# The mixer of an S4, Mamba and FFN tower: head products in their own unit, scans in two halves, norm sums two units at a time

## What was changed

- Head products of unit u are made in unit u, behind the projection of the next x; D*x is added at the end of VectorE's unit. Before, both were one unit later.
- The four scans of the next unit are made two ahead of the convolution and two at the end. Its decays are asked for one unit earlier.
- The sums of squares of two units go into one PSUM tile (rows 0, 32, 64, 96; four products of 129 columns). Root, table loads and reciprocal (129 columns) come once for two units; the result goes to DRAM and is broadcast to 128 partitions by DMA.
- The output projection of the batch before is made one tile at a time in groups 3 to 6. Before, it was two tiles each in groups 2 and 3. Buffers of gated outputs: 8 (before 4); residual and its load go by tiles.
- B is held compactly, and the C times B product reads 32 rows of it. The last token's dt is loaded by DMA in each batch.
- In SP's list the next batch's xn and the decays come first in a unit.

```diff
@@ SyncE
+            decays(1, 0, 1, 1)
...
+            def broadcast_rs(b, k):
+                count = 8 * b + (2 * k + 1)
+                sp.wait_ge(normed, count)
+                sp.wait_ge(rs_done, count)
+                sp.dma_start(scratch["rs"], sd[0:P:32, :]).then_inc(rs_out, 16)
+                sp.wait_ge(rs_out, 64 * b + 16 * (k + 1))
+                rows = scratch["rs"].rearrange("(e h) n -> h e n", h=2)
+                sp.dma_start(rs[:, :, 0:L1], rows[0].partition_broadcast(P)).then_inc(rs_in, 16)
+                sp.dma_start(rs[:, :, L1:L], rows[1][:, 1:L1].partition_broadcast(P)).then_inc(rs_in, 16)
...
+                    if g == GROUPS - 1 and not last(b):
+                        sp.wait_ge(tile_full, Mamba.base(b, g - 1) + Mamba.z(b, g - 1) + 2)
+                        sp.dma_start(xn[:, :, :, :], scratch["xn"][b + 1]).then_inc(xn_in, 16)
+                    if not (last(b) and g >= GROUPS - 2):
+                        sp.wait_ge(heads_done, u + 1)
+                        if g < GROUPS - 2:
+                            decays(u + 2, b, g + 2, g % 2)
+                        else:
+                            decays(u + 2, b + 1, g + 2 - GROUPS, g % 2)
+                    if Mamba.sums(b, g):
+                        broadcast_rs(b, Mamba.duo(0, g))
@@ TensorE
-            def norm(tile, q, n):
-                pe.wait_ge(sq_summed, n + 1)
+            def norm(tile, q, w, count):
+                pe.wait_ge(sq_summed, 2 * w + 2)
                 pe.wait_ge(tile_free, tile - PB + 1)
-                nc.tensor.matmul(pi[q][:, 0:L], ones_g[:, :], sq[:, 0, :], start=True, stop=True).then_inc(tile_full, 1)
+                for e in range(2):
+                    for h in range(2):
+                        rows = slice(32 * (2 * e + h), 32 * (2 * e + h) + 32)
+                        ins = nc.tensor.matmul(pi[q][rows, 0:L1], ones_g[:, :], sq[:, e, P * h:P * h + L1],
+                                               start=True, stop=True)
+                ins.then_inc(tile_full, count)
...
-                        nc.tensor.matmul(pg[:, 0:L], bz[:, g // 4, g % 4, 0:P], cs[:, g // 4, :], start=True, stop=True)
+                        of = slice(SD * (g % 4), SD * (g % 4) + SD)
+                        nc.tensor.matmul(pg[:, 0:L], bs[of, g // 4, 0:P], cs[of, g // 4, :],
+                                         start=True, stop=True, tile_position=(SD * (g % 4), 0))
...
                     if g == GROUPS - 1:
-                        previous()
                         sums()
                         if not last(b):
                             pe.wait_ge(xn_in, 16 * (b + 2))
-                            project_bc(tile + 1, q + 1)
+                            project_bc(tile + 2, q + 2, 0)
+                        heads(u, g % 2)
+                        if not last(b):
+                            project_bc(tile + 2, q + 2, 1)
                             project_x(tile + x, q + x, 0)
                             project_z(tile + z, q + z, 0)
                     else:
                         project_x(tile + x, q + x, g + 1)
                         sums()
-                        previous()
+                        heads(u, g % 2)
                         project_z(tile + z, q + z, g + 1)
-                        if Mamba.out_half(b, g) is not None:
-                            out_project(tile + Mamba.OUT, q + Mamba.OUT, b - 1, Mamba.out_half(b, g))
+                        if Mamba.out_tile(b, g) is not None:
+                            out_project(tile + Mamba.out(b, g), (q + Mamba.out(b, g)) % PB, b - 1, Mamba.out_tile(b, g))
@@ VectorE
                     tokens(u, g % 2, b, g)
                     weigh(u, g % 2)
                     tile, nt = Mamba.base(b, g), Mamba.norm(b, g)
+                    follows, count = not (last(b) and g == GROUPS - 1), 16 * (4 * b + (g + 1) // 2 + 1)
+                    if follows:
+                        scan(u + 1, (g + 1) % 2, count, 0, 2)
                     if g < GROUPS - 1:
                         convolve(Mamba.pair(b, g + 1), (g + 1) % 2, 2 * (g + 1), tile)
-                    if not (static(b) and b == 0 and g == 0):
-                        output(u - 1, (g - 1) % 4, (g - 1) % 8)
-                    if not Mamba.starts(b, g):
-                        invert(u - 2, tile + nt)
-                    if g == GROUPS - 1 and not last(b):
+                    elif not last(b):
...
+                    if Mamba.sums(b, g):
+                        invert(Mamba.duo(b, g), tile + nt)
                     if g == 0:
                         tail_weights(b)
-                    if not (last(b) and g == GROUPS - 1):
-                        scan(u + 1, (g + 1) % 2, 16 * (4 * b + (g + 1) // 2 + 1))
+                    output(u, g % 8, g % 8)
+                    if follows:
+                        scan(u + 1, (g + 1) % 2, count, 2, GH)
@@ placement
+    def sums(b, g):
+        return g % 2 == 1 and not (static(b) and b == 0 and g == 1)
+    def settles(b, g):
+        return g % 2 == 0 and not (static(b) and b == 0 and g < 4)
+    def out_tile(b, g):
+        return g - 3 if 3 <= g <= 6 and not (static(b) and b == 0) else None
```

More of the change, by code:

```diff
@@ L740, in norm, with tiles, duo, out @@
         return 0 if g == GROUPS - 1 else 2
-    OUT = 5
     @staticmethod
-    def out_half(b, g):
-        return g - 2 if g in (2, 3) and not (static(b) and b == 0) else None
+    def tiles(g):
+        return 2 if g == GROUPS - 1 else 1
+    @staticmethod
+    def duo(b, g):
+        return 4 * b + (g - 3) // 2
+    @staticmethod
+    def out(b, g):
+        return 5 if g % 2 else 4
+    @staticmethod
+    def out_tile(b, g):
+        return g - 3 if 3 <= g <= 6 and not (static(b) and b == 0) else None
+    @staticmethod
+    def splits(b, g):
+        if g == GROUPS - 1:
+            return 8 * b
+        return 8 * (b - 1) + 2 + 2 * g if g < 3 and not (static(b) and b == 0) else None
     @staticmethod
@@ L796, in mamba_phase @@
         small_in, consts, setup = sem("small_in"), sem("consts"), sem("setup")
-        xn_in, h_in, h1_out = sem("xn_in"), sem("h_in"), sem("h1_out")
+        xn_in = sem("xn_in")
+        h_in, h1_out = ([sem(f"{x}{i}") for i in range(2)] for x in ("h_in", "h1_out"))
         ident_there = sem("ident_there")
@@ L838, in _, with load_h, store_h1, load_tail @@
             decays(0, 0, 0, 0)
[L840 to L848, removed]
+            decays(1, 0, 1, 1)
+            def load_h(b, j):
+                if not (static(b) and b == 0 and j < 2):
+                    sp.wait_ge(h1_done, 4 * b + j - 1)
+                sp.dma_start(hb[:, j % 2, :], scratch["h"][b][:, j, :]).then_inc(h_in[j % 2], 16)
+            def store_h1(b, j):
+                sp.wait_ge(h1_done, 4 * b + j + 1)
+                sp.dma_start(scratch["h1"][b][:, j, :], h1[:, j % 2, :]).then_inc(h1_out[j % 2], 16)
+            def load_tail(b):
+                if not (static(b) and b == 0):
+                    sp.wait_ge(tailw_done, 2 * b)
+                sp.dma_start(tail_dt[:, :], scratch["dt_tail"].rearrange("b h o -> b (h o)")[b].partition_broadcast(P)
+                             ).then_inc(tail_in, 16)
+            load_tail(0)
             def piece(b, j):
@@ L872, in batch @@
                             load_h(b - 1, 0)
[L873 to L877, removed]
-                    if g == GROUPS - 1 and not last(b):
-                        sp.wait_ge(tile_full, Mamba.base(b, g - 1) + Mamba.z(b, g - 1) + 2)
-                        sp.dma_start(xn[:, :, :, :], scratch["xn"][b + 1]).then_inc(xn_in, 16)
-                    if not (last(b) and g == GROUPS - 1):
-                        if not (static(b) and b == 0 and g == 0):
[L884 to L888, removed]
+                            load_h(b - 1, 1)
+                    if g == 1 and not (static(b) and b == 0):
+                        store_piece(b - 1, 2)
+                    if 4 <= g <= 7 and not (static(b) and b == 0):
+                        store_h1(b - 1, g - 4)
+                        if g < 6:
+                            load_h(b - 1, g - 2)
+                    if g == 2 and not last(b):
+                        load_tail(b + 1)
                     if g in store_at:
[L890 to L893, removed]
+                        store_piece(b, store_at[g])
+                    for j in load_at.get(g, ()):
+                        load_piece(b, j)
             batches(sp, batch)
[L896 to L901, removed]
+            store_piece(NB - 1, 2)
+            broadcast_rs(NB, -1)
+            load_h(NB - 1, 0)
+            load_h(NB - 1, 1)
+            for j in range(KT):
+                store_h1(NB - 1, j)
+                if j < 2:
+                    load_h(NB - 1, j + 2)
+            for j in range(2):
+                sp.wait_ge(h1_out[j], 16 * 2 * NB)
             for j in range(3):
@@ L1004, in sums @@
                     def sums():
-                        if not Mamba.starts(b, g):
```

(103 more changed lines are left out.)

193 lines of the change are left out of this document (86 added, 107 removed).

## The program it belongs to

```python
h = _L0_tok_ref(x, ...)                       # S4 kernel, (16, 256, 512)
h = concat([cls_tok, h], axis=1)              # (16, 257, 512)
h = h + _L0_attn_ref(_layernorm(h), ...)      # the mixer, where the change acts
h = h + _L0_ffn_ref(_layernorm(h), ...)

# _L0_attn_ref, 32 heads of 64, 8 groups, state 32
zxbcdt = (hidden_states @ W_in + b_in) * mup_vector
z, xBC, dt = ...
xBC = silu(conv(xBC, kernel 4) + conv_b)      # x, B, C
dt = softplus(dt + dt_bias)
a  = exp(dt * -exp(A_log))
states = associative_scan(a, dt * x * B)
y  = einsum(states, C) + D_param * x
y  = y * silu(z)
var = mean(y*y) in each of 8 groups of 256 channels
y  = y * rsqrt(var + EPS) * norm_w
return y @ W_out + b_out
```

## Baseline

| what | value |
|---|---|
| median time | 3428.8 us |
| profiled execution: time, span | 3425.89 us, 3424.3 us |
| granted TensorE clock, mean over the span | 0.96 |
| TensorE matmul, VectorE, ScalarE, GpSimd busy | 85%, 63%, 47%, 31% |
| 1300 to 1440 us (mixer): TensorE, VectorE, ScalarE, GpSimd busy | 123.28, 116.48, 93.00, 65.53 of 140 us; clock 0.98 |
| VectorE, D*x added to the head products (L1260), two a unit | 475 ns each |
| ScalarE, table loads around the square root (L1098, L1102), one each a unit | 1283 ns each |
| transposes of two units in a row, with no output projection between them | start at 1300.54 and 1309.47 us |
| ScalarE silu of x (L1060), one a unit | 626 ns |
| median time to landing of a unit's decays | 4.3 us |

### Profiler output for the unedited kernel

How to read it: one execution, slowest core, us unless ns; L and a number is a source line. 1 busy time by engine, 2 the same in 40 slices (tenths; PEclk the granted TensorE clock), 3 DMA queues, 4 the chain that set the end, 5 groups by cost and what they waited for, 6 DMA issues and landing times. The chain is left out here.

```text
span 3424.3 us, 65006 instructions
## 1 busy us (share of the span) xinstructions
PE 2903.3 (85%) x24200; PEld 2432.8 (71%) x24200; DVE 2152.8 (63%) x3306; ACT 1598.0 (47%) x2771; POOL 1068.8 (31%) x1247
## 2 busy tenths in 40 slices
PE   0665568898889888988898889967999999999999
PEld 0664447777667766776677667744888888888888
DVE  7875769887888788878887888845322322322331
ACT  2114547665666566656665666635222322322321
POOL 3552224454445444544454445431001000000100
PEclk9999779999999999999999999978999999999999
DMA  2048522232222222322232222222000000000000
GB/s 57 0 61 227 171 79 87 90 100 72 75 91 100 72 75 91 99 72 75 90 100 72 75 91 100 81 97 90 14 24 16 13 14 26 13 14 26 14 13 13
DMA packets 86302, 230.26 MB, mean 67 GB/s; under 512 B 10400, under 2 KB 28320, under 8 KB 85792
## 3 DMA queue, kind: packets, MB, share of 16 engines
q1 hardware_dynamic: 83744, 217.92, 20.5%
q10 hardware_dynamic: 2304, 8.42, 0.6%
HBM read 179.25 MB, written 47.06 MB: 66 GB/s over the span
## 5 line engine op out<-in xcount | busy, mean ns | idle before, releaser
L911 PE MATMUL m_pi<-m_xn,w_hi 128*128 128x257 f16 x4608 | 798.9, 278 | 51.8 <-ACT m_acc L1047 33.3
L911 PE MATMUL m_pi<-m_xn,w_lo 128*128 128x257 f16 x2304 | 636.1, 276 | 0.0
L911 PEld LDWEIGHTS m_pi<-m_xn,w_hi 128*128 128x128 f16 x4608 | 444.5, 99 | 143.6 <-ACT m_acc L1047 42.0
L1209 DVE SCALAR_TENSOR_TENSOR m_acc<-m_xb,m_cw,m_acc 128x257 f32<-128x257 f32 x960 | 437.9, 525 | 98.3 <-ACT m_acc L1047 98.2
L1227 DVE TENSOR_TENSOR_SCAN m_dec<-m_dec,m_ident 128x386 f32<-128x386 f32 x512 | 444.7, 931 | 62.2 <-DMA m_dec<-scratch_a 61.2
L1648 ACT ACTIVATE f_sg<-f_pg,ws_ug 128x257 f32<-128x257 f32 x256 | 122.1, 477 | 733.1 <-PE f_pg L1563 733.0
L1700 DVE SCALAR_TENSOR_TENSOR f_mid<-f_pu,ws_ug,f_sg 128x257 f32<-128x257 f32 x256 | 124.3, 486 | 443.1 <-PE f_pu L1563 443.1
L1563 PE MATMUL f_pg<-f_x,ug_hi 128*128 128x257 f16 x2048 | 357.9, 275 | 16.9 <-issue 9.9
L1563 PE MATMUL f_pu<-f_x,ug_hi 128*128 128x257 f16 x2048 | 356.3, 275 | 0.0
L1317 POOL TENSOR_TENSOR m_tailx<-m_xs,m_tailw 128x2 f32<-128x2 f32 x128 | 24.5, 191 | 883.1 <-DVE m_yg L1260 791.8
L911 PE MATMUL m_pi<-m_yn_hi,o_hi 128*128 128x257 f16 x1024 | 282.6, 276 | 5.5 <-POOL m_yn_lo L1335 5.5
(11 more groups left out here) (227 smaller groups left out, 6057.9 us busy)
## 6 DMA issues: line engine op xcount, KB each, us to landing
m_dec<-scratch_a SPq DMA_DIRECT2D x128, 772.0 KB, 4.3
p_wst<-in_W_in SPq DMA_DIRECT2D x16, 576.0 KB, 5.5
p_hb<-scratch_h SPq DMA_DIRECT2D x16, 514.0 KB, 6.8
scratch_xn<-p_xsp ACTq DMA_DIRECT2D x16, 514.0 KB, 5.3
m_xn<-scratch_xn SPq DMA_DIRECT2D x16, 514.0 KB, 4.3
m_hb<-scratch_h SPq DMA_DIRECT2D x32, 257.0 KB, 3.9
scratch_h<-m_h SPq DMA_DIRECT2D x32, 257.0 KB, 3.6
f_h<-scratch_h SPq DMA_DIRECT2D x16, 514.0 KB, 4.8
```

The costliest lines, as they stand in the source:

```text
L911: ins = nc.tensor.matmul(dst, w(k), x(k), start=k == 0 and m == 0, stop=k == k_tiles - 1 and m == 2)
L1209: STT(out=acc[:, slot, j, :], in0=xb[:, slot, j, k:k + L], scalar=cw[:, c + j, k:k + 1], in1=acc[:, slot, j, :], op0=ALU.mult, op1=ALU.add ...
```

## Forecast, written ahead of the run

No one engine was taken to bound the mixer: VectorE sets units without output projection, TensorE those with it. From 112.5 to 105.5 us a batch, 16 batches give 90 to 110 us; 90 taken, so 3340 us, range 3290 to 3405.

## On the chip

The kernel now needs 3.1% less time.

The kernel after takes 3320.55 us (median of four runs, 3311.90 to 3325.61) where the kernel before took 3428.18 beside it: a ratio of 0.9686, 95% interval 0.9662 to 0.971, or 107.6 us less. The forecast was 3340 us.

What follows compares the result with a forecast made beforehand.

Steps and rivals of the forecast that it cites:

- No one engine bounds the mixer; units alternate.: Mixer before: VectorE sets units without output projection (11.1 us against TensorE's 8.9), TensorE the two with half a projection each.
- The units' lengths after: Mixer after: four units of 14.2 us set by TensorE, groups 0 to 2 at 10, group 7 at 18 to 19; 105.5 a batch.
- The units' lengths before: Mixer before: two units of 19.5 us, five of about 11.3, group 7 at 17; 112.5 a batch.
- 90 us in all: Whole kernel: gain taken from 5.5 to 7 us a batch, which over 16 batches gives 90 to 110 us.
- The round between TensorE and VectorE: Mixer after: heads and outputs in the same unit make handovers that add 1 us in each of 128 units.
- the x tiles cover the head products' wait for weighing: Mixer units after: head products wait for VectorE's weighing, but TensorE's work on x tiles covers it; no size given.
- way to the other side: Mixer: handovers add 1 us in each of 128 units, on top of 90 us lost; about 3460 us; slower 0.13.
- late norms: Mixer, in the slower case: norms arriving late would lose the 90 us of forecast gain.
- the norm's trip through DRAM: Mixer: hidden two units behind, except after the last batch, where it costs about 6 us.

## Afterwards

### Why the prediction was right, and where its sizes were not

**The main cause.** The mixer took 1643.7 us instead of 1766.7 from its first to its last transposes, and two things in the change carry this: the output projection spread as one tile each over four units (before, two tiles each in two), and VectorE's inversion done once for two units on 129 columns. With both taken back (two tiles each in two units, and 1.28 us more in each unit of VectorE) the mixer took 1758.3 us, all but 8 us of the way back. With only the projection taken back it took 1705.2 us, with only VectorE's work taken back 1679.0. The 8 us that are left come from one profile of each kernel and are no more than two runs of one kernel differ. They hold the rest of the change: the order (head products in their own unit, earlier decays, divided scans), the compact B, and ScalarE's table loads at half their number (ScalarE's busy time in the mixer fell from 1127 to 878 us). These were not tried one by one, except the divided scans.

**Where in the mixer.** The starts of the tokens' products on VectorE mark the units. Means over the whole mixer, in us:

| | before | after | after, projection in two units | after, VectorE's work put back | after, both |
|---|---|---|---|---|---|
| groups 1 to 6 together, batches 1 to 14 | 78.7 | 74.8 | 77.7 | 75.8 | 80.2 |
| group 7 and the group 0 behind it, twelve turns of the loop over batches | 35.4 | 30.2 | 31.7 | 31.2 | 32.3 |
| the same, three borders outside the loop | 29.9 | 29.5 | 29.9 | 30.9 | 31.4 |

Groups 1 to 6 gave 4.0 us a batch, 56 us in all, and both edits together take more than this back. The twelve turns of the loop gave 5.1 us each, 61 us in all, and the two edits take back less than half of this. The other borders gave next to nothing. At the turns TensorE started the next batch 3.2 to 4.3 us after its last input was there in the kernel before, with nothing in the profile to wait for, and 0.1 to 0.7 us after it in the kernel after; over the twelve turns this adds up to 44 us and 4 us. Against the kernel before, the rest of the change thus gained 36 us at the turns (35.4 to 32.3) and lost 20 us in groups 1 to 6 (78.7 to 80.2); its head products wait 72 us for the weighing. Which of its parts made the late starts go away, and what causes them, no run shows.

**"No one engine bounds the mixer; units alternate."** Right. Each unit is about as long as its longer engine. Taking a tile out of a crowded unit saved 5.3 us there (18.5 to 13.15 us and 19.0 to 13.65), and where it went it cost 3.8 and 3.9 us (10.2 to 14.0, 9.8 to 13.65), because VectorE had been the longer one. For the same reason only a part of VectorE's relief counts. 1.28 us a unit, 164 us in all, cost 35 us when put back beside the spread projection and 53 us beside the concentrated one. In the kernel before, a reciprocal shortened by 0.8 us a unit (about 100 us in all) gave 18 us, and 39 us when the wait for the decays' DMA was taken away too; VectorE's wait for transposes went up from 144 to 237 us. So the two parts do not need each other: each is worth more where the other is missing.

**The units' lengths after.** Four units with an output tile were put at 14.2 us each: they took 13.15, 13.65, 14.0 and 13.65. Groups 0 to 2 were put at 10 us each: 10.9, 11.2 and 9.1. Group 7 was put at 18 to 19: 19.2. The batch was put at 105.5 us, and batches 1 to 14 averaged 104.9. This step held nearly in each part.

**The units' lengths before.** Two units were put at 19.5 us, five at 11.3 and group 7 at 17. Measured: 15.0 and 19.1 for the two; 13.4, 10.45, 13.0, 10.5 and 10.7 for groups 0, 1, 4, 5 and 6; 21.2 for group 7. The sum was near (112.5 against 113.4), its parts were not. For groups 1 to 6 the forecast has 84.2 us before and 76.8 after, so 7.4 gained, and 4.0 were measured. For group 7 with the next group 0 it has 28.3 and 28.5 us; that is near the borders outside the loop (29.9 and 29.5), but at the turns it was 35.4 and 30.2. The late start at the turns is a term that the prediction did not have. So one term was too large and one was missing, and they nearly made up for each other: 7 us a batch were forecast and 8.5 measured. That the sum came this close is in part luck. The "90 us in all" taken from it was too small, as the mixer alone gave 123.

**The round between TensorE and VectorE.** The prediction said that the x tiles cover the head products' wait for weighing. Nearly: TensorE waited 23 us for it in the whole mixer. It takes both VectorE's lighter list and the divided scans: with 1.28 us more a unit the wait was 64 us, with the projection concentrated as well 72, and with VectorE's work unchanged but all four scans at the end of its unit 73. The prediction's way to the other side was a round that adds 1 us in each of 128 units, and it did not come. Its 3460 us is about 3340 and these 128 us; the 90 us lost by late norms, named beside them, are not in that sum.

**The divided scans** are not what carries the gain. With all four scans at the end of VectorE's unit the mixer took 14 us more (23 in the whole time, by its ratio to the kernel before): the convolution waits 131 us more for its tiles, and VectorE waits 88 us less for the transposes.

**The end of the mixer and the FFN.** The prediction put the norm's trip through DRAM behind the last batch at 6 us and nothing else outside the mixer. That the trip is hidden elsewhere held: GpSimd waited for it once, 7.4 us at the very end. But the output projection of the last batch started 33 us after the last transposes instead of 24, 10 us later than before, and the FFN took 16 us more. The FFN's part was not foreseen at all. Together with 3 us gained ahead of the mixer these terms take the gain from 123 to 103 us in the profiled pair, 107.6 in the medians. So the time fell 19 us under the forecast, inside its range, by a mixer term that was too small and an FFN term that was missing, which pull opposite ways.

The last batch's inversion and its trip, in the trace after; after it GpSimd still has two products, and ScalarE and GpSimd the split into high and low parts:

```profile
2133.21 0.96 DVE L1324 RECIPROCAL m_sd<-m_sd 128x129 f32<-128x129 f32 x1 [15.90 <-ACT m_sd L1155]
2134.25 0.50 SPq L910 DMA_DIRECT2D scratch_rs<-m_sd  x1
2135.83 0.38 SPq L913 DMA_DIRECT2D m_rs<-scratch_rs  x1
2136.25 0.47 SPq L914 DMA_DIRECT2D m_rs<-scratch_rs  x1
...
2140.38 2.40 POOL L1384 TENSOR_TENSOR m_yg<-m_yg,m_rs 128x514 f32<-128x514 f32 x2 [7.38 <-DMA m_rs<-scratch_rs]
```

From the end of the reciprocal to the first normalising product 6.2 us pass, where it was 0.1 us before: this is the 6 us of the prediction. The rest lies on both sides of it. The last sums of squares come no later than before (14.4 us after the last transposes, 17.0 before). But from them to the reciprocal 7.0 us pass instead of 1.8, as ScalarE takes the root only behind its conversions of the pair of units before, which GpSimd normalises first (2.40 us from 2128.36). And from the first normalising product to the projection it is 4.7 us instead of 3.1, because two units are left instead of one. The reciprocal itself is 0.8 us shorter.

### What to carry to other kernels

Where two engines take turns in bounding the units of a stage, write down both engines' work for each unit and look at the sum of the larger ones, not at each engine's mean. Extra work of one engine belongs where the other is the longer one, in small pieces: here a tile of 5.3 us cost 3.8 where it went. Relief of the second engine counts only in the units that it bounds, between a sixth and a third of its length here. Measure the turns of a loop apart from the borders that are written out: here half of the mixer's gain stood at twelve turns, and no count of the engines' work showed it. A change's own extra steps at the end of a stage, which the next stage can't hide, want their own term in the sum.

### What the runs showed of the hardware

A VectorE instruction with two operands in SBUF was held up behind a GpSimd one. In group 1 of a batch of the kernel after the six convolution instructions took 4.03 us, and 2.45 in groups 0 and 2. The longest one is on VectorE here, and the product beside it on GpSimd:

```profile
1415.43 1.50 DVE L1265 SCALAR_TENSOR_TENSOR m_acc<-m_xb,m_cw,m_acc 128x257 f32<-128x257 f32 x1
```

```profile
1415.24 1.40 POOL L1377 TENSOR_TENSOR m_yg<-m_yg,m_zs 128x514 f32<-128x514 f32 x1
```

It took 1.50 us where the median is 0.48, and ended 0.3 us after the product. The first of the six took 1.03 us, beside another GpSimd product that reads SBUF (from 1412.14 us). In group 0 the same product stands beside scans, whose second operand is in PSUM, and two of these took their usual 1.80 us. The Trainium skill states in SBUF — State Buffer, Who interferes with whom, that a VectorE instruction with two inputs in SBUF contends with a GpSimd instruction that reads SBUF, and that the ports they share are an exclusive lock; this trace agrees, with 1.50 us beside such a product and 0.48 without. The 1.6 us a batch of group 1 fall in a unit that VectorE bounds. The six also took 3.49 and 4.00 us in groups 3 and 4, where VectorE waits for TensorE anyway. Moving the product was not tried.

Sums of squares on 32 output rows each overlapped. For two units, four products of 129 columns each (as two passes) stood 0.35 us ahead of the head products behind them, where one product of 257 columns took 0.53 us by the same measure (1304.29 to 1304.82 us before):

```profile
1411.91 0.43 PE L1012 MATMUL m_pi<-m_sq,m_ones_g 128*32 128x129 f32 x8
...
1412.26 0.66 PE L1002 MATMUL m_py<-m_dec,m_xt 128*64 128x257 f32 x4
```

At the rate of the longer one, eight passes of 129 columns would take 1.06 us (an estimate: 0.53 us for two passes of 257). The Trainium skill states in TensorE: Matmul & The Clock Gate, Part 3: Packing small matmuls — row/col tiling, that products on different 32 x 32 tiles of the array run at once; the row agrees, with 0.35 us.

The FFN took 1067.1 to 1072.7 us in the five kernels that were built on the new mixer, and 1050.4 to 1056.6 us in the three with the old one, with no edit in it. The trace names one new wait, before the up products, which all five have and none of the three; first after and then with the concentrated projection:

```profile
PE f_pu L1620 <- issue: 12.4, 5, 3.0
```

```profile
PE f_pu L1624 <- issue: 10.2, 5, 2.5
```

These are five stops of 1.7 to 3.1 us in the kernel after in which the profile shows nothing that TensorE waits for. Both kinds of kernel also have five such stops before the gate products (9.9 us before, 9.8 after). The FFN's loop over pairs of batches turns five times, and the stops of a kind lie 131 to 137 us apart, one for each turn. They are of a kind with TensorE's late starts of 3.2 to 4.3 us at the turns of the mixer's loop in the kernel before, of which 0.1 to 0.7 us are left after, and with the 1.8 us that VectorE stood ahead of its weighing (19.8 us in 12 recorded times, in the kernel after). So the same source can gain or lose such stops when another part of the program changes. What they are was not tried; the cause stays open.

TensorE stood still for 18.2 us ahead of the last output projection, and the granted clock was 0.50 (1.2 GHz) between 2126 and 2136 us and 0.69 between 2145 and 2150. The first products of the projection were then 0.21 us apart instead of 0.11; from 2150 us the clock was 1.00 (2.4 GHz). The kernel before had the same at that place (0.50, then 0.58 from 2261 to 2266 us), so a gap at the end of a stage costs a little more than its length in both.
